# Partial tiles in the early tables of a routed two-expert FFN, all quarters written out

### What does this kernel compute?

```python
# x: (2, 1024, 256), ctx: (2, 77, 256); D = 256, E = 8 experts, K = 2, H = 1024
xn = layernorm(x)
h = tanh((ctx @ Ws)[:, None, :, :] + (xn @ W)[:, :, None, :] + b)   # 2048 x 77 x 256 values
att = softmax(h @ w + (1 - q_mask) * -1e30, axis=-1)
txt = att @ ctx
x = x + tanh(g_xattn) * (tanh(txt @ Wcw.T) * xn + tanh(txt @ Wcb.T))

xn = layernorm(x)
probs = softmax(xn @ router_w.T)
vals, idx = top_k(probs, 2)
out = 0
for e in range(8):                       # only the two chosen experts count for a token
    w = sum(where(idx == e, vals, 0))
    out += w * (gelu(xn @ w1[e].T) @ w2[e].T)
x = x + tanh(g_ffn) * out
```

### What was edited?

- The early tables hold 5, 6 and 6 tiles, and they may name part-filled tiles: behind an expert's full tiles its remainder is ranked against those of the others, and the largest remainders fill the table. Rows that such a tile takes from beyond its own are masked by a gate from a one-hot row of the expert (`tab_o`, `gates`). There are 40 tiles in all, 17 in the early tables and 23 in the last.
- All four quarters are written out. A tile stands every 8 blocks from block 62 on (block 22 of quarter 1), with a pause at the table in quarter 2: 12 up projections stand among the blocks, in place of 8.
- The settling steps stand earlier in the following quarter (`DVE_S`, `ACT_S`, `PE_S`), between single ACT instructions where needed, and ACT adds the text term itself for more of the first 13 blocks. rho has two banks.
- y_sb has two buffers and meta four; an up projection's GELU no longer waits for the y of the tile before it.
- Behind the quarters 5 up projections stand ahead of the first tile of the last table, and the loop over the rest takes four tiles a turn. The pads are written three times (8 transfers each); the 17 fill transfers at the start become one.

```diff
-FQ = 4
-FC = 6
-TA = 1 + 2 * FQ
-TB = TA + FC
...
+TABLES = (5, 6, 6)
+BASE = (0, 5, 11, 17)
+SURE = 17
...
+NT = worst_case()
+NT_LAST = NT - SURE
+TABLES = TABLES + (NT_LAST,)
...
+        meta = sb("meta", [P, 4, 2])
+        gates = sb("gates", [P, 2, E])
         hgT = sb("hgT", [P, 2, HC, P])
-        y_sb = sb("y_sb", [P, D])
+        y_sb = sb("y_sb", [P, 2, D])
...
-        rho = bank("rho")
+        rho = [bank("rho0"), bank("rho1")]
...
-        PE_S = {0: "turn_scores", 13: "turn_x2", 15: "logits", 18: "count"}
-        ACT_S = {6: "exp", 8: "tanh", 19: "exp_router"}
-        DVE_S = {5: "mask", 8: "gates", 10: "x1", 12: "stats", 14: "x2", 17: "x2T", 20: "top2",
-                 22: "place", 24: "table"}
-        def steps(**at):
-            table = {k: (m, name) for name, ks in at.items() for m, k in enumerate(ks)}
-            assert len(table) == FQ * len(at)
-            return table
-        PE_F = steps(up0=(4, 11, 19, 29), up1=(5, 12, 20, 30), down0=(7, 14, 22, 32), down1=(8, 15, 23, 33))
-        PE_X = {6: 0, 13: 1, 27: 2, 31: 3}
-        ACT_F = steps(gelu=(6, 13, 21, 31))
-        DVE_F = steps(x=(10, 17, 30, 35), meta=(9, 16, 27, 36), y=(12, 19, 28, 37))
-        DIRECT = (range(0, NBLK, 3), range(30), range(27))
+        PE_S = {4: "turn_x2", 5: "logits", 7: "count"}
+        ACT_S = {(1, 2): "exp", (2, 3): "tanh", (8, 1): "exp_router"}
+        DVE_S = {3: ("scores_out",), 4: ("mask",), 5: ("gates",), 6: ("x1", "stats"), 8: ("x2",), 9: ("x2T",),
+                 10: ("top2",), 11: ("place",), 14: ("ranks",), 16: ("table",)}
+        UP = tuple(62 + 8 * i for i in range(5)) + tuple(106 + 8 * i for i in range(7))
+        EARLY = len(UP)
+        TURN = (59,) + tuple(u + 3 for u in UP[:4]) + tuple(u - 5 for u in UP[5:]) + (UP[-1] + 3,)
+        DOWN = tuple(u + 12 for u in UP[:4]) + (102,) + tuple(u + 12 for u in UP[5:])
+        GELU = tuple(u + 6 for u in UP)
+        XOUT = tuple(t + 5 for t in TURN)
+        YOUT = tuple(d + 7 for d in DOWN)
...
-            return n, n - (1 if n == CG and k in DIRECT[q if isinstance(q, int) else -1] else 0)
+            if q == 0:
+                return n, n - (1 if n == CG and k in DIRECT0 else 0)
+            return n, n - (3 if k < 7 else 1 if k < 13 else 0)
...
+            def pads(nth):
+                sp.wait_ge(padrow_ok, nth + 1)
+                for e in range(E):
+                    r = sp.value_load(pad_r[0:1, e:e + 1], min_val=0, max_val=NROWS - P)
+                    sp.dma_start(scratch[bass.ds(r, P), :], pad[:]).then_inc(pads_in, 16)
+            def settled(q, padded):
+                sp.wait_ge(table_ok, q + 1)
+                sp.wait_ge(pads_in, 16 * E * padded)
+                sp.wait_ge(scattered, 16 * 2 * TPQ * (q + 1))
+                sp.wait_ge(x1_out, 16 * (q + 1))
...
+            for i in range(0, 5):
+                xs_load(i, i % 2)
+            x1_store(1)
+            res_load(2)
+            pads(1)
+            settled(1, 2)
+            for i in range(5, 9):
+                xs_load(i, i % 2)
+            x1_store(2)
+            res_load(3)
+            for i in range(9, 11):
+                xs_load(i, i % 2)
+            settled(2, 2)
+            for i in range(11, 15):
+                xs_load(i, i % 2)
+            x1_store(3)
+            for i in range(15, 17):
+                xs_load(i, i % 2)
+            pads(2)
+            settled(3, 3)
+            xs_load(SURE, SURE % 2)
+            with sp.Fori(0, QUADS) as n:
+                for u in range(1, 5):
+                    xs_load(SURE + u + 4 * n, (SURE + u) % 2)
...
-                act.wait_ge(h_ps_ok, i)
-                act.wait_ge(y_ok, i)
+                act.wait_ge(h_ps_ok, i + 1)
+                if not (isinstance(i, int) and i < 2):
+                    act.wait_ge(y_ps_ok, i - 1)
...
+            gelu(11, 1)
+            settle("exp", NQ - 1)
+            gelu(12, 0)
+            settle("tanh", NQ - 1)
+            gelu(13, 1)
+            gelu(14, 0)
+            settle("exp_router", NQ - 1)
...
-                    pe.wait_ge(y_ok, i + 1)
+                    if not (isinstance(i, int) and i == 0):
+                        pe.wait_ge(y_ok, i)
...
+            step(12, 0, 7, True)
+            step(13, 1, 7, True, behind=lambda: settle("turn_x2", NQ - 1))
+            step(14, 2, 8, True, early=lambda: settle("logits", NQ - 1), late=lambda: settle("count", NQ - 1))
...
+                    if q != 2:
+                        v.tensor_tensor(pad_r[:], region[:], cum[:, 0, :], ALU.add).then_inc(padrow_ok, 1)
+                elif step == "ranks":
+                    ranks(q)
+                elif step == "table":
+                    table(q)
+            def ranks(q):
+                tlink(v.tensor_tensor(left[:], cum[:, 0, :], worked[:], ALU.subtract))
+                tlink(v.tensor_scalar(full_i[:], left[:], 1.0 / P, -0.498046875, ALU.mult, ALU.add))
+                tlink(v.tensor_copy(full[:], full_i[:]))
+                v.scalar_tensor_tensor(grain[:, E:2 * E], full[:], -float(P), left[:], ALU.mult, ALU.add)
+                tlink(v.tensor_tensor_scan(end[:, 0:E], ones[:, 0:E], full[:], 0.0, ALU.mult, ALU.add))
+                v.tensor_tensor(first[:, 0:E], end[:, 0:E], full[:], ALU.subtract)
+                tlink(v.scalar_tensor_tensor(key[:], grain[:, E:2 * E], float(E), iota8[:], ALU.mult, ALU.subtract))
+                tlink(v.tensor_tensor(beats[:], key[:].unsqueeze(1).to_broadcast([P, E, E]),
+                                      key[:].unsqueeze(2).to_broadcast([P, E, E]), ALU.is_gt))
+                v.scalar_tensor_tensor(start[:], worked[:], -float(PADROW), region[:], ALU.add, ALU.add)
+                tlink(v.tensor_reduce(first[:, E:2 * E], beats[:], AX.X, ALU.add))
+                tlink(v.tensor_scalar(first[:, E:2 * E], first[:, E:2 * E], end[:, E - 1:E], None, ALU.add))
+                v.tensor_scalar(end[:, E:2 * E], first[:, E:2 * E], 1.0, None, ALU.add)
+                v.scalar_tensor_tensor(place_at[:, 0:E], first[:, 0:E], -float(P), start[:], ALU.mult, ALU.add)
+                tlink(v.tensor_tensor(shift[:], full[:], first[:, E:2 * E], ALU.subtract))
+                tlink(v.scalar_tensor_tensor(place_at[:, E:2 * E], shift[:], float(P), start[:], ALU.mult, ALU.add))
+            def table(q):
+                n, at = TABLES[q], BASE[q]
+                whole = [P, n, 2 * E]
+                tile_no = iotan[:, 0:n].unsqueeze(2).to_broadcast(whole)
+                v.tensor_tensor(owns[:, 0, 0:n, :], first[:].unsqueeze(1).to_broadcast(whole), tile_no, ALU.is_le)
+                tlink(v.tensor_tensor(owns[:, 1, 0:n, :], end[:].unsqueeze(1).to_broadcast(whole), tile_no, ALU.is_le))
+                v.scalar_tensor_tensor(what[:, 0, 0:n, :], tile_no, float(P),
+                                       place_at[:].unsqueeze(1).to_broadcast(whole), ALU.mult, ALU.add)
+                tlink(v.tensor_tensor(owns[:, 0, 0:n, :], owns[:, 0, 0:n, :], owns[:, 1, 0:n, :], ALU.subtract))
+                v.tensor_tensor(what[:, 0, 0:n, :], what[:, 0, 0:n, :], owns[:, 0, 0:n, :], ALU.mult)
+                v.tensor_tensor(tab_o[:, at:at + n, :], owns[:, 0, 0:n, 0:E], owns[:, 0, 0:n, E:2 * E], ALU.add)
+                tlink(v.tensor_tensor(what[:, 1, 0:n, :], owns[:, 0, 0:n, :],
+                                      iota16[:].unsqueeze(1).to_broadcast(whole), ALU.mult))
+                tlink(v.tensor_reduce(tabf[:, :, 0:n], what[:, :, 0:n, :], AX.X, ALU.add))
+                v.tensor_scalar(tab_r[:, at:at + n], tabf[:, 0, 0:n], float(PADROW), None, ALU.add)
+                v.tensor_copy(tab_e[:, at:at + n], tabf[:, 1, 0:n]).then_inc(table_ok, 1)
...
+                if not (isinstance(i, int) and i < 4):
+                    dve.wait_ge(added, 16 * (i - 2))
+                v.tensor_copy(meta[:, slot4, 0:1], xs[:, slot4 % 2, D:D + 1])
+                v.tensor_tensor(gates[:, slot4 % 2], xs[:, slot4 % 2, D + 1:ROW],
+                                tab_o[:, bass.ds(i, 1), :].rearrange("p o e -> p (o e)"), ALU.mult).then_inc(meta_ok, 1)
+                dve.wait_ge(meta_ok, 2 * i + 1)
+                v.tensor_reduce(meta[:, slot4, 1:2], gates[:, slot4 % 2], AX.X, ALU.add).then_inc(meta_ok, 1)
+            def y_out(i, slot4):
                 dve.wait_ge(y_ps_ok, i + 1)
-                dve.wait_ge(added, 16 * (i + 1))
-                dve.wait_ge(meta_ok, i + 1)
-                e = dve.value_load(tab_e[0:1, bass.ds(i, 1)], min_val=0, max_val=E - 1)
-                v.tensor_scalar(y_sb[:], y_ps, meta[:, par, bass.ds(e + 1, 1)], None, ALU.mult).then_inc(y_ok, 1)
+                dve.wait_ge(meta_ok, 2 * i + 2)
+                if not (isinstance(i, int) and i < 2):
+                    dve.wait_ge(added, 16 * i)
+                v.tensor_scalar(y_sb[:, slot4 % 2, :], y_ps, meta[:, slot4, 1:2], None, ALU.mult).then_inc(y_ok, 1)
...
+            settle("scores_out", 3, 1)
+            y_out(10, 2)
```

(158 more changed lines are left out.)

349 lines of the change are left out of this document (136 added, 213 removed).

### What does the profiler show before the change?

How to read it: one execution, slowest core, us unless ns; L and a number is a source line. 1 busy time by engine, 2 the same in 40 slices (tenths; PEclk the granted TensorE clock), 3 DMA queues, 4 the chain that set the end, 5 groups by cost and what they waited for, 6 DMA issues and landing times. The chain is left out here.

```text
span 657.5 us, 10960 instructions
## 1 busy us (share of the span) xinstructions
PE 538.8 (82%) x3506; PEld 348.2 (53%) x3507; DVE 354.3 (54%) x1093; ACT 359.8 (55%) x324; POOL 117.5 (18%) x98
## 2 busy tenths in 40 slices
PE   3786786676679887779887988689999999999994
PEld 2321121120135453334443687579888888888883
DVE  4899998998877768768778465011111111111110
ACT  0599999999997988988988621101111111111110
POOL 2000000014001152101152123301221111111221
PEclk9899899887998999989989999889999999999998
DMA  4105920103203115204025354655555555555542
GB/s 119 32 1 217 371 63 0 33 9 131 104 1 104 19 68 184 81 0 112 8 72 178 91 157 136 186 160 162 166 167 181 185 172 166 160 160 161 168 152 25
DMA packets 31180, 76.66 MB, mean 117 GB/s; under 512 B 4368, under 2 KB 23824, under 8 KB 24880
## 3 DMA queue, kind: packets, MB, share of 16 engines
q1 hardware_dynamic: 23520, 66.32, 30.0%
q0 software_dynamic: 7632, 9.98, 7.9%
HBM read 61.91 MB, written 14.38 MB: 116 GB/s over the span
## 5 line engine op out<-in xcount | busy, mean ns | idle before, releaser
L478 ACT ACTIVATE hbuf<-hbuf 128x1536 f32<-128x1536 f32 (+2 forms) x160 | 247.3, 1576 | 23.6 <-DVE hbuf L769 23.2
L769 DVE TENSOR_SCALAR hbuf<-featT,txtb 128x512 f32<-128x512 f32 (+1 forms) x519 | 214.8, 481 | 27.4 <-PE rho L573 22.4
L573 PE MATMUL rho<-hbuf,wpad 128*32 128x512 f32 x1232 | 172.8, 637 | 67.7 <-ACT hbuf L480 41.5
L498 ACT ACTIVATE hgT<-h_ps 128x1024 f32<-128x1024 f32 x41 | 42.0, 1025 | 234.2 <-PE h_ps L620 222.2
L631 PE MATMUL y_bank<-w_sb,hgT 128*128 x672 | 162.1, 393 | 9.2 <-issue 7.4
L620 PEld LDWEIGHTS h_ps<-xsT,w_st 128*128 128x128 f32 x1312 | 155.7, 195 | 19.6 <-issue 18.1
L620 PE MATMUL h_ps<-xsT,w_st 128*128 128x128 f32 x1312 | 159.6, 280 | 2.5 <-ACT hgT L498 2.2
L631 PEld LDWEIGHTS y_bank<-w_sb,hgT 128*128 128x128 f32 x672 | 126.7, 195 | 44.5 <-issue 28.5
L441 POOL DMA_INDIRECT out<-y_sb,meta x42 | 71.5, 1702 | 374.0 <-DVE y_sb L925 285.9
L573 PEld LDWEIGHTS rho<-hbuf,wpad 128*32 128x32 f32 x1232 | 29.0, 110 | 170.1 <-ACT hbuf L480 88.2
L480 ACT ACTIVATE hbuf<-featT,txtb 128x512 f32 (+1 forms) x97 | 68.6, 707 | 0.0
(11 more groups left out here) (121 smaller groups left out, 180.4 us busy)
## 6 DMA issues: line engine op xcount, KB each, us to landing
w_st<-in_w SPq DMA_DIRECT2D x41, 1024.0 KB, 4.9
w_sb<-in_w SPq DMA_DIRECT2D x8, 1024.0 KB, 14.1
xs<-row_scratch SPq DMA_DIRECT2D x41, 132.5 KB
row_scratch<-pad SPq DMA_DIRECT2D x17, 132.5 KB, 19.1
hgT<-in_x SPq DMA_DIRECT2D x4, 512.0 KB, 3.6
x_res<-in_x SPq DMA_DIRECT2D x4, 512.0 KB, 6.6
out<-x_res SPq DMA_DIRECT2D x4, 512.0 KB
out<-y_sb,meta POOLq DMA_INDIRECT x42
```

Of the source, the lines that this page charges most:

```text
L478: ins = s.activation(h, h, ACT.Tanh)
L498: s.activation(hgT[:, par].rearrange("p c k -> p (c k)"), h_ps[:], ACT.Gelu).then_inc(hg_ok, 1)
L573: ins = t.matmul(rho[32 * j:32 * j + 32, :], wpad[:, c, 31 - r:63 - r], hbuf[:, k % HB, j, :], start=(k == 0), stop=(last and c == DC - 1) ...
L769: ins = v.tensor_scalar(hbuf[:, k % HB, j:j + 1, :], featT[:, c, bass.ds(q, 1), :], txtb[:, c, bb, CG * r + j:CG * r + j + 1], None, ALU.add)
```

### How fast was the old version?

| | |
|---|---|
| time, median of 3 | 660.33 us (658.63 to 661.09) |
| the profiled execution's own time | 659.24 us |
| its span in the profile | 657.5 us |
| busy: PE, PE weight load | 538.8 us (82%), 348.2 us (53%) |
| busy: ACT, DVE, POOL | 359.8, 354.3, 117.5 us |
| up projections (L620), down projections (L631) | 159.6 us x1312, 162.1 us x672 |
| tanh on ACT (L478, L480) | 247.3 us, 68.6 us |
| GELU on ACT (L498) | 42.0 us x41 |

### What was predicted before the run?

Up to 367.6 us ScalarE's tanh blocks were taken to pace the kernel, behind that TensorE's tiles. The terms: 660.3 - 31 - 10 + 2 - 2 = 619 us, 8 in 10 between 607 and 636 us.

### What happened to the run time?

Run time went down by 7.0%.

| | before | after |
|---|---|---|
| time, median (10 runs each) | 658.66 us (656.09 to 661.09) | 612.35 us (608.43 to 614.87) |
| ratio, with its 95% interval | | 0.930 (0.9273 to 0.9327) |
| span of the profiled execution | 657.5 us | 611.1 us |

The account below looks back on a forecast made before the run.

Parts of the forecast that it names:

- Four tiles fewer behind the last table: Last stretch: 23 tiles in place of 27 at 7.8 us each, 31 us less, which nothing hides.
- The pace of the remaining tiles: Tail of the last stretch: two y buffers give perhaps 2 us, with a tile taken at 7.8 us.
- The settling of quarter 3: Between quarters and last stretch: 6.7 us add wait gone, pads overlap ranking, longer table code; 10 us less.
- The quarters: Among the blocks: 3.5 more tiles, three GELUs (6 us), against 17.1 us of ScalarE waits mostly going; 2 us longer.
- The rival: Quarters PE bound, tiles and rankings holding up tanh, last chain no shorter: 676 us; chance of slower 0.06.

### Why was the prediction nearly right, and what cancelled in it?

The kernel takes the tokens in four quarters, numbered 0 to 3, in each of which ScalarE works through 40 blocks of tanh; in the following quarter it settles where their rows go (routing and a table of tiles). A tile is 128 rows of one expert. Some tiles run among the blocks, the others behind the last table, in the last stretch.

The forecast was 619 us with a range of 607 to 636 us; measured were 612.35 us, against 658.66 us before in the same comparison. Direction and range held. Of its four terms, the tiles were right to a microsecond; the gain in pace was more than six times the forecast one, the cost in the quarters was six times the forecast one, and the settling gained half as much again. That the total came out 7 us from the forecast is in part luck.

**Four tiles fewer behind the last table (forecast 31 us less, right).** This is the main cause. The kernel before, with nothing changed but that it runs 23 tiles behind its last table in place of 27, took 629.75 us, a ratio of 0.952 to the unedited kernel beside it, and its last stretch was 30.3 us shorter. The step is sound because TensorE had hardly any slack there (211.0 busy of 220 us), so a tile that leaves the stretch leaves the time. The early tables name 17 tiles now, where 14 filled ones and an empty one ran before the last table, and the up projections fell from 41 to 40 in all.

**The pace of the remaining tiles (forecast 2 us less, measured 13.3 us).** This step was mis-sized, and for the wrong reason. It took 7.8 us a tile as TensorE's own price and gave the 2 us to the second y buffer. But 23 tiles take 184.7 us in the changed kernel and 198.0 us in the one before, and over the last 20 tiles the GELUs stand 7.24 and 7.77 us apart. (From the first GELU to the last the 23 tiles differ by 10 us of the 13.3; the rest lies at the two ends of the stretch.) The trace before had given it away: PE was idle there for 9 of 220 us, and the first two GELUs stood 7.24 us apart. Part of the lost time even counts as busy. These are the turn and the down projection of one tile before:

```profile
531.40 0.38 PE L609 MATMUL xsT_bank<-ident,xs 128*128 128x128 f32 x2
532.22 3.72 PE L631 MATMUL y_bank<-w_sb,hgT 128*128 x16 [0.44 <-issue]
```

Their starts are 0.82 us apart (0.66 us on average from 440 to 600 us), in the changed kernel always 0.22 us. Six runs narrowed down what set 7.77 us:

- It was neither the place of TensorE's register read (put back late in the changed kernel: 7.24 us; put early in the kernel before: 7.72 us), nor the wait of y for the add before it (7.24 us with that wait), nor the chain of VectorE's steps between that wait and the y (7.24 us with it put in; 7.74 us with the y moved 0.7 us forward in the kernel before, where the add then landed no earlier, 5.6 us behind the issue of the weight load).
- Holding only the row and weight loads back until the add of four tiles earlier had landed made the changed kernel slower by 5.3 us (617.67 us) and its pace 7.48 us. In the kernel before that hold came from one copy on VectorE: it freed the row buffer, and it waited for that same add.

These are rows of the kernel before around one such step, from the timelines of VectorE, SyncE and GpSimd in turn (start, us, what, idle before):

```profile
528.12 0.17 DVE L929 COPY meta<-xs 128x9 f32<-128x9 f32 x1 [3.53 <-DMA out<-y_sb,meta]
...
535.98 0.17 DVE L929 COPY meta<-xs 128x9 f32<-128x9 f32 x1 [3.74 <-DMA out<-y_sb,meta]
```

```profile
529.12 0.33 SPq L352 DMA_DIRECT2D xs<-row_scratch  x1
530.29 0.33 SPq L356 DMA_DIRECT2D w_st<-in_w  x1
```

```profile
530.30 1.55 POOL L441 DMA_INDIRECT out<-y_sb,meta  x1 [6.30 <-DVE y_sb L925]
```

The copy runs at 528.12 us; 2.2 us later the weight load is issued, and at the same moment the next add; the add lands only at about 536.0 us, 5.7 us after its issue, together with the load, and only then does the next copy run. That is a ring of 7.8 us, and it is what the tiles took. In the windows of that trace the 16 DMA engines are busy for 0.80 to 1.01 of the time from 531 to 535 us. In the changed kernel the copy stands right behind the turn of its tile and does not wait for a recent add, so the loads leave early, and an add lands 3.8 us after its issue. The Trainium skill ("Trainium Kernel Development and Optimization", Key Constraints) says that transfers issued from the queues of SyncE, ScalarE and GpSimd all run on the same 16 DMA engines and interleave; the traces agree, with 3.8 us for the add where it seldom meets the load, 5.4 us with the loads held back and 5.7 us before.

What stays open is the other half. The hold alone brings back 0.24 of 0.53 us a tile, so the ring is shown as a cause of the slower pace and not as the only one. The rest may be that the ring closes fully only where each y waits for the add as well, so that add and load always start together. That isn't shown: the hold and the wait of y in one kernel weren't tried, and the loop of four tiles in place of two wasn't tried alone.

**The settling of quarter 3 (forecast 10 us less, measured 15.0 us).** The forecast named two gains, the wait for the add that held the only y buffer (6.7 us) and the pads issued while the last table is still being made. Both are seen, and the term was too small. Holding the last eight pads until the table was written, as before, took the stretch from 44.0 to 51.6 us and the kernel to 617.93 us. Making each y wait for the add before it took the stretch to 46.9 us, and with a register read on top to 50.8 us. The pads give 7.6 us and the y buffer 1.5 to 2.9 us of the 15.0; what gives the rest, some 5 us, wasn't tried. The forecast also misread the pads: it took them to need 14 us, where their issue took 9.3 us before and 11.3 us after. TensorE still waits 3.88 us for the first row tile there; the forecast said a little.

**The quarters (forecast 2 us more, measured 12.0 us).** This step failed. It had a fifth tile bring TensorE near full in the last quarter, and it let three more GELUs (6 us) be paid for by ScalarE's 17.1 us of waits for up projections. Those waits did go (1.4 us are left from 110 to 377 us), but they lay in quarters 2 and 3 alone, since quarter 1 had no tiles. Quarter 1, which got three tiles and the settling in fewer blocks, went from 78.4 to 92.8 us, more than the whole 12.0 us. ScalarE works 5.8 us more in it (82.0 for 76.2 us) and stands idle for 8.6 us more, which the forecast had at nothing. In one run with most of TensorE's tile work left out, the three quarters took 11.7 us less, but quarter 1 still took 89.8 us. So most of the 11.7 us lay in quarters 2 and 3, and 11.4 us of quarter 1's growth stayed. The GELUs, the settling steps closer together and the table code are the candidates for it. How it divides among them stays open, and so does what the clock has in it, since TensorE's granted clock in quarter 1 was 0.91 of full speed before, 0.85 after and 0.79 in that run. The 12.0 us are themselves one trace against one; over four traces of each the difference is about 10 us. An early tile isn't free either way: 12 us for four more up projections among the blocks, the closer settling included, are at most 3 us each, against 7.6 us each in the last stretch (30.3/4).

**The rival.** The strongest way to slower had the tiles cost the quarters 35 us and the three rankings 12 us, with a last chain no shorter, and 676 us in all. The quarters did pay, but 12 us, and the settling got 15 us shorter.

Summed as measured: +0.2 + 12.0 - 15.0 - 30.3 - 13.3 = -46.4 us of span. As forecast: +2 - 10 - 31 - 2 = -41 us. The quarters' error of 10 us and the pace's of 11 us cancelled.

### What carries over to other kernels?

Moving work from a stage in which an engine is full to one in which it has gaps pays the difference of two prices, and each has to be read from its own stage: here 7.6 us for a tile in the full stage and at most 3 us in the gaps. Where an engine is busy for 96% of a stretch, look for who sets the missing 4%: a wait that frees a buffer only when some other transfer has landed can tie loads to stores and pace everything. And a gap that sits in front of one instruction needn't be that instruction's fault: shorten it, and see whether the period changes, not the gap.

### What did the runs show that I had not expected?

- A gap moved without becoming smaller. Reading the expert number early in the kernel before removed the 0.2 to 0.7 us ahead of the down projections, and 0.2 to 0.5 us appeared ahead of the up projections; the pace went from 7.77 to 7.72 us.
- An indirect add of 128 rows of 256 float32 landed 3.8 us (median) after its issue in the changed kernel and 5.4 us with the loads held back, beside a weight load of 1024 KB that takes 4.9 us.
- The add's landing followed the weight load and not its own issue: issued 0.7 us earlier in the kernel before, it still landed 5.6 us behind the issue of the load.
- The register read of the expert number took TensorE's sequencer 0.3 us (median) in the kernel before, and the down projection stood 0.4 to 0.9 us behind the start of its turn. With the read at the same place in the changed kernel it stood 0.22 us behind, as with the read early. So the same read shows in one kernel and is hidden in the other.
- Less work went with a lower clock. With 52 of the 442 recorded matmuls gone from quarter 1, TensorE was busy for 67.2 us in place of 70.0, at a granted clock of 0.79 in place of 0.85.
